# A transformer layer on one core: the batch loop written out, the first k parts sent by ScalarE's queue, layer norm scaled on GpSimd, and a new table of positions

## The chip, the cores and the metric

The kernel runs on one core of a Trainium2 chip. The metric is device microseconds (us) of one execution, the median of several runs. The engines are called as in the profile: PE is TensorE (PEld its weight loads), DVE is VectorE, ACT is ScalarE, POOL is GpSimd, and SP is SyncE, which here only issues DMAs.

## The reference

```python
xn = _layernorm(x)                      # x: 16 x 512 x 128, float32
x = x + attn(xn, Wqkv, Wout) + ffn_block(xn, ...)

# attn: 16 heads of 8
scores = einsum('bhqd,bhkd->bhqk', q, k) / sqrt(8)
e = exp(clip(scores - max(scores), -50, 50))
out = (e / (sum(e) + 1e-6)) @ v @ Wout.T

# ffn_block(src): a second attention, with rope on q and k, low-rank k and v
x = rmsnorm(src + attention(src) @ Wo) * norm1_w
shared = swiglu(x @ W_shared_in) @ W_shared_out
w = top 2 of 8 experts, of the group with the larger gate
routed = sum over e of (swiglu(x @ W1_shared) @ W2_experts[e]) * w[:, e]
return rmsnorm(x + shared + routed) * norm2_w
```

Both attentions are full: for every batch element and every one of 16 heads a 512 x 512 matrix of scores, twice.

## The kernel before, in words

One batch element is 512 rows in four tiles of 128. Its work is spread over several passes: pass `b` runs an even step and an odd step of 64 quarters each (`t` = 0 to 63, one quarter is one head's tile of 128 x 512 scores). In the even step PE makes the scores of the plain attention of element `b` (`score`, L551) and, beside them, the shifted scores of the rope attention of `b - 1` (`shift`, L566); in the odd step the rope scores of `b` and the shifted plain ones of `b`. DVE takes the negated maximum of every tile of scores (`maximum`, L851), ACT the exponential of every shifted tile (`weigh`, L694), and PE multiplies these weights with the values four quarters at a time (`value`, L586). In the odd step the weights are also clipped from both sides: three heads of four on POOL (`clip`, L1048, four tiles at once), the fourth on DVE in two halves (L859).

Everything else is a side job. PE's side jobs share one PSUM bank (`side_ps`): a job may start when the engine that reads the bank has emptied it. `EVEN` and `ODD` give the quarter at which PE issues each job, `AT` the quarter at which DVE or ACT does its part (their positions behind a job count from the job's quarter). POOL has no quarters: its functions `even` and `odd` list its work, and each piece waits for what it needs. All engines run in the order written; semaphores alone tie them together. The side jobs that matter here are:

- the layer norm of the next element: `bn_stats` and `bn_aggr` on DVE (L927, L932), then on POOL the variance plus epsilon and its power of -1/2 (`spread_of_x`, L1170, L1173), then the scaling of four tiles on DVE at quarters 59 to 62 of the even step (L937). PE transposes the result at quarter 0 of the odd step (`xnT`).
- q and k: PE multiplies, ACT and DVE and POOL split each into three bfloat16 parts (`part`, L954, `third` L1147). SP then lays the parts out for the matmuls: `place_qk` issues 24 DMAs per group of heads, 12 for q (L429) and 12 for k (L431). The first scores wait for all 24.
- the experts: eight matmul jobs `exp0` to `exp7` in the odd step (L658), which ACT scales into `spread` (L728) and POOL adds up (`mix`, L1110 to L1115).
- `divide` on POOL (L1133) gives the normalised heads, which PE multiplies with the output weights (`y_plain`, `y_rope`, L615). `place_v` (L1024) puts values where `value` reads them. `square_x1` on POOL and `mean_square` on DVE (L878) begin an RMS norm, `root` on POOL and `scale` on ACT go on with it, and `norm_weight` on POOL ends it.

`all_steps` runs the passes: -1 to 2 are written out, 3 to 14 are a loop on every engine, whose semaphore targets are computed in registers, and 15 to 18 are written out again.

Of the kernel before, what the change touches and what calls it, by code (L numbers as in the profile page):

```python
# [31 lines left out]
ALU = mybir.AluOpType  # L32
# [5 lines left out]
B, S, D = 16, 512, 128  # L38
H, DH = 16, 8
NT = S // 128  # L40
# [22 lines left out]
EVEN = [("v0", [1]), ("x1T", [3]), ("max_rope1", [5]), ("v1", [9]), ("gates", [12]), ("up0", [13]), ("down0", [18]),  # L63
        ("up1", [21]), ("down1", [26]), ("up2", [28]), ("down2", [33]), ("up3", [36]), ("down3", [41]),
        ("shared_out", [45]), ("max_plain0", [49]), ("y_plain", [53])]
ODD = [("xnT", [0]), ("q_plain", [4]), ("k_plain", [8]), ("max_plain1", [11]), ("exp0", [14]), ("exp1", [17]),
       ("exp2", [21]), ("exp3", [25]), ("exp4", [29]), ("exp6", [33]), ("exp5", [37]), ("y_rope", [40]),
       ("exp7", [46]), ("max_rope0", [49]), ("q_rope", [53]), ("k_rope", [56])]
# [7 lines left out]
AT = {"merge": 40, "invert": 28, "hi0": 6, "hi1": 7, "mid0": 11, "mid1": 16, "copy1": 18, "copy0": 52, "z": 33,  # L76
      "shares": 34, "top": 25, "square_x1": 44, "scale_x1": 50, "square_out": 7, "scale_out": 15, "stats": 40,
      "moments": 53, "norm": 59, "act_x1T": 0, "act_max_rope1": 1, "act_up": 1, "act_max_plain0": 1, "act_v": 1,
      "act_max_plain1": 1, "act_xnT": 1, "act_q_plain": 1, "act_q_plain_2": 3, "act_k_plain": 0,
      "act_k_plain_2": 3, "act_exp": 0, "act_max_rope0": 0, "dve_gates": 0, "dve_up": 2, "dve_down": 1,  # L80
      "dve_y_plain": 2, "dve_shared_out": 0, "dve_q_plain": 2, "dve_k_plain": 1, "dve_y_rope": 3, "dve_job": 1,
# [67 lines left out]
def layer_kernel(nc, x, wq, wkcT, wk, wvcT, wvp, wvr, wo, w_up, w_out, w2, w_gate, bias, norms, consts, out):  # L149
    ctx = ExitStack()  # L150
    with ctx:
# [229 lines left out]
        def all_steps(eng, even, odd, after_first=None):  # L381


            for b in range(-1, FIRST_LOOP):
                even(b)
                odd(b)
                if b == -1 and after_first:
                    after_first()
            with eng.Fori(FIRST_LOOP, LAST_LOOP + 1) as b:
                even(b)  # L390
                odd(b)
            for b in range(LAST_LOOP + 1, B + 3):
                even(b)
                odd(b)
# [5 lines left out]
        def _(sp):  # L400
# [16 lines left out]
            def place_qk(b, lag, a, gh):  # L417
# [8 lines left out]
                for t in range(TERMS):  # L426
                    for ab in range(2):
                        row, c = HALF * ab + 8 * t, 2 * gh + ab
                        sp.dma_start(qt[a][row:row + 8, 4 * gh:4 * gh + 4, :],  # L429
                                     q_parts[a][c:128:4, Q_PART[t], :]).then_inc(qk_landed[a][gh], 16)  # L430
# [848 lines left out]
```

## Time and profile before

| what | value |
|---|---|
| median of 3 runs | 2034.52 us (2024.22 to 2035.41) |
| profiled execution, its own time | 2030.97 us |
| its span, first to last instruction | 2028.7 us |
| mean granted TensorE clock | 0.971 |
| busy share of the span, PE / DVE / ACT / POOL | 91% / 81% / 71% / 56% |

Busy times count an engine's own instructions, not its waits, branches, semaphores or DMA issues. Matmuls overlap and their ends are modelled, so PE's 91% is not PE at its peak. The profiled execution's own time is 2.3 us longer than its span.

### The profile page before, as it was taken

To read this page: it belongs to the slowest core of one execution; us is meant where nothing else is said; L and a number is where in the kernel's file an instruction comes from. 1 tells how busy PE (TensorE), PEld (TensorE's weight loads), DVE (VectorE), ACT (ScalarE), POOL (GpSimd) and SP (SyncE) were. 2 spreads that over 40 slices of the span, in tenths; PEclk is the share of its full clock that TensorE was granted. 3 is DMA by queue.
4 is the path that set the end of the run, shared out by engine and by line. 5 is a ranking of instruction groups with operands and counts; after the bars stand their busy time and mean duration, and the time that the engine had idled before them with its cause. 6 is when DMAs were issued, how large, how long until landed. Compare 5 with 4: busy or idle time off the path is not lost.

```text
span 2028.7 us, 43912 instructions
## 1 busy us (share of the span) xinstructions
PE 1837.6 (91%) x10244; PEld 551.9 (27%) x10244; DVE 1642.4 (81%) x2805; ACT 1441.1 (71%) x3095; POOL 1129.9 (56%) x1695
## 2 busy tenths in 40 slices
PE   4888899999999999999999999999999999999964
PEld 1122222322222232222223232232223223222221
DVE  4999898979889897988989898888989798897110
ACT  1377677877777778777777777777777777777622
POOL 2253538476564837557483755648374664747244
PEclk9999999999999999999999999999999999999978
DMA  3112221212112221212222121222212121220100
GB/s 101 48 52 81 59 76 58 76 55 82 55 56 77 59 77 49 84 55 59 74 59 78 51 82 54 67 67 57 78 57 77 54 70 63 57 76 29 44 24 5
DMA packets 120255, 125.89 MB, mean 62 GB/s; under 512 B 35196, under 2 KB 86780, under 8 KB 119932
## 3 DMA queue, kind: packets, MB, share of 16 engines
q1 hardware_dynamic: 120072, 124.18, 20.2%
q14 instruction: 157, 1.29, 0.2%
q8 instruction: 26, 0.43, 0.1%
HBM read 29.11 MB, written 22.02 MB: 25 GB/s over the span
## 4 chain that ended last, share of the span: by engine, by line
PE 60%; DVE 20%; issue 10%; SPq 4%; ACT 3%; POOL 1%; DMA 1%; DVEq 1%; ACTq 0%; POOLq 0%
PE score_ps L551 16%; PE o_ps L586 15%; DVE negmax L851 14%; PE side_ps L658 12%; PE side_ps L645 6%; PE side_ps L627 3%; SPq L429 2%; SPq L431 2%; PE shift_ps L566 2%; PE side_ps L615 2%; PE side_ps L650 1%; PE side_ps L631 1%; DVE weights L859 1%; ACT weights L694 1%; PE side_ps L640 1%
## 5 line engine op out<-in xcount | busy, mean ns | idle before, releaser
L851 DVE TENSOR_REDUCE negmax<-score_ps 128x1 f32<-128x512 f32 x2048 | 1302.5, 682 | 215.5 <-PE score_ps L551 202.4
L694 ACT ACTIVATE weights<-shift_ps 128x512 f32<-128x512 f32 x2048 | 1120.3, 603 | 328.3 <-PE shift_ps L566 296.4
L551 PE MATMUL score_ps<-kt,qt 48*128 48x512 bf16 x2048 | 678.1, 396 | 94.8 <-DVE negmax L851 78.1
L566 PE MATMUL shift_ps<-qt,kt 51*128 51x512 bf16 x2048 | 671.4, 390 | 2.5 <-ACT weights L694 1.8
L586 PE MATMUL o_ps<-weights,vt 128*32 128x512 f32 x4096 | 556.6, 616 | 0.0
L1048 POOL TENSOR_SCALAR weights<-weights 128x2048 f32<-128x2048 f32 x192 | 364.3, 1897 | 225.9 <-ACT weights L694 213.1
L551 PEld LDWEIGHTS score_ps<-kt,qt 48*128 48x128 bf16 x2048 | 147.1, 94 | 886.6 <-DVE negmax L851 791.2
L658 PE MATMUL side_ps<-w_sb,hidden 128*128 128x512 f32 x512 | 255.2, 621 | 22.5 <-ACT spread L728 14.0
L728 ACT ACTIVATE spread<-side_ps,gate 128x128 f32<-128x128 f32 x512 | 159.5, 372 | 153.5 <-PE side_ps L658 153.5
L566 PEld LDWEIGHTS shift_ps<-qt,kt 51*128 51x128 bf16 x2048 | 152.1, 94 | 50.1 <-ACT weights L694 37.7
L645 PE MATMUL side_ps<-x1T,w_up_sb 128*128 128x512 f32 x256 | 152.4, 679 | 11.3 <-DVE hidden L896 5.6
L1110 POOL TENSOR_TENSOR two<-spread 128x256 f32<-128x256 f32 x128 | 97.5, 761 | 107.6 <-ACT spread L728 80.9
L859 DVE TENSOR_SCALAR weights<-weights 128x1024 f32<-128x1024 f32 x128 | 127.4, 996 | 0.0
L586 PEld LDWEIGHTS o_ps<-weights,vt 128*32 128x32 f32 x4096 | 81.4, 108 | 168.2 <-issue 161.9
L658 PEld LDWEIGHTS side_ps<-w_sb,hidden 128*128 128x128 f32 x512 | 87.0, 189 | 140.5 <-issue 62.4
L1113 POOL TENSOR_TENSOR one<-two 128x128 f32<-128x128 f32 x128 | 67.8, 529 | 10.0
L627 PE MATMUL side_ps<-xnT,wq_sb 128*128 128x512 f32 x96 | 60.5, 715 | 11.1 <-DVE q_rest L954 8.1
L1115 POOL TENSOR_TENSOR out_sb<-out_sb,one 128x128 f32<-128x128 f32 x128 | 63.4, 495 | 10.0
L1041 POOL TENSOR_TENSOR out_sb<-out_sb,norm_sb 128x512 f32<-128x512 f32 x16 | 20.3, 1268 | 81.2 <-ACT out_sb L738 81.2
L1133 POOL TENSOR_TENSOR headsT<-heads_raw,inv_wide 128x512 f32<-128x512 f32 x32 | 45.3, 1415 | 32.9 <-DMA inv_wide<-inv_rows 29.0
L896 DVE SCALAR_TENSOR_TENSOR hidden<-tanh,side_ps 128x512 f32<-128x512 f32 x64 | 43.6, 681 | 23.4 <-ACT tanh L779 23.4
L878 DVE TENSOR_REDUCE sums<-tanh 128x4 f32<-128x512 f32 x32 | 21.8, 680 | 48.5 <-POOL tanh L1152 39.0
(108 smaller groups left out, 1387.7 us busy)
## 6 DMA issues: line engine op xcount, KB each, us to landing
qt<-q_parts SPq DMA_DIRECT2D x768, 32.0 KB
kt<-k_parts SPq DMA_DIRECT2D x768, 32.0 KB
o_rows<-o_sb SPq DMA_DIRECT2D x64, 256.0 KB, 2.0
swung<-turned SPq DMA_DIRECT2D x64, 128.0 KB, 2.4
heads_raw<-o_rows SPq DMA_DIRECT2D x64, 128.0 KB
inv_wide<-inv_rows SPq DMA_DIRECT2D x32, 256.0 KB, 3.2
x_in<-in_x_dram SPq DMA_DIRECT2D x16, 256.0 KB, 2.9
xn_mid<-xn_new SPq DMA_DIRECT2D x16, 256.0 KB, 3.0
```

Source lines behind the costliest of these rows:

```text
L551: pe.matmul(score_ps[:, score_bank(a, t), :], qt[a][row:row + HROWS, slot, 128 * tile:128 * tile + 128], kt[a][row:row + HROWS, slot, :], ...
L566: pe.matmul(shift_ps[:, shift_bank(a, t), :], kt[a][row:row + HROWS + MROWS, slot, 128 * tile:128 * tile + 128], qt[a][row:row + HROWS + M ...
L586: mm = pe.matmul(o_ps[32 * j:32 * j + 32, :], vt[a][:, tile, 4 * (quad // 2) + j, 16 * ab:16 * ab + 32], weights[:, 4 * (quad % 2) + j, ti ...
L627: pe.matmul(to, w, xnT[:, :], start=True, stop=True).then_inc(side_full[at], 1)
L645: pe.matmul(to, w_up_sb[:, w, :], x1T[:, :], start=True, stop=True).then_inc(side_full[at], 1)
L658: mm = pe.matmul(to, hidden[:, 2 + c, 128 * tile:128 * tile + 128], w2_sb[:, c, 512 * e:512 * e + 512], start=(c == 0), stop=(c == 1))
L694: act.activation(weights[:, i % 8, tile, :], shift_ps[:, shift_bank(a, t), :], ACT.Exp, scale=SCALE).then_inc(weighed, 1)
L728: last = act.activation(spread[:, n % 2, e, :], bank(f"exp{n}")[:, 128 * e:128 * e + 128], ACT.Copy, scale=gate[:, n // 2, 4 * (n % 2) + e ...
L851: dve.tensor_reduce(negmax[:, i // 8, tile, i % 8:i % 8 + 1], score_ps[:, score_bank(a, t), :], AX.X, ALU.max, negate=True).then_inc(max_t ...
L859: dve.tensor_scalar(half, half, FLOOR, None, ALU.max).then_inc(clip_dve, 1)
L1048: pool.tensor_scalar(weights[:, i % 8], weights[:, i % 8], CEILING, FLOOR, ALU.min, ALU.max).then_inc(clip_pool, 1)
L1110: pool.tensor_tensor(two[:], spread[:, n % 2, 0:2, :], spread[:, n % 2, 2:4, :], ALU.add).then_inc(mixed, 1)
```

## The change

Five things are different.

1. `all_steps` writes out all passes -1 to 18; there is no loop.
2. The k parts of the plain attention of element 0 are issued by ACT, at the end of its odd step of pass -1: 24 DMAs, for both groups of heads. SP issues only the q parts there. ACT waits for the high, the middle and the low parts one after the other, where SP waits for all three before its first DMA.
3. The four scalings of the layer norm move from DVE to POOL, behind the power of -1/2.
4. POOL's lists have another order: in the even step `split_max` and `square_out` come ahead of `turn`, and the second half of the router ahead of `place_v` and `divide`; in the odd step `mix` 0, 2 and 4 come earlier and `divide` and `root` later among the clips; `third` takes q first.
5. The table has other numbers. Two of its lines:

```diff
-       "exp2", [21]), ("exp3", [25]), ("exp4", [29]), ("exp6", [33]), ("exp5", [37]), ("y_rope", [40]),
+       "exp2", [21]), ("exp3", [25]), ("exp4", [29]), ("exp5", [33]), ("exp6", [37]), ("y_rope", [40]),
...
-      "shares": 34, "top": 25, "square_x1": 44, "scale_x1": 50, "square_out": 7, "scale_out": 15, "stats": 40,
+      "shares": 36, "top": 27, "square_x1": 47, "scale_x1": 53, "square_out": 5, "scale_out": 16, "stats": 36,
```

Further, `moments` goes from 53 to 49, `v1` from 9 to 8, `gates` from 12 to 11, `k_plain` from 8 to 9, `max_rope0` from 49 to 50 and `k_rope` from 56 to 57; ACT reads the banks of `max_rope1`, `up0` to `up3` and `max_plain1` one quarter earlier; the rope parts `hi0`, `hi1` and `mid1` go from 6, 7 and 16 to 8, 11 and 24.

The code of items 1 to 3:

```diff
-            for b in range(-1, FIRST_LOOP):
+            for b in range(-1, B + 3):
                 even(b)
                 odd(b)
                 if b == -1 and after_first:
                     after_first()
-            with eng.Fori(FIRST_LOOP, LAST_LOOP + 1) as b:
-                even(b)
-                odd(b)
...
+        def place_term(eng, a, gh, t, ab, is_q):
+
+            row, c = HALF * ab + 8 * t, 2 * gh + ab
+            to, parts, part = (qt, q_parts, Q_PART) if is_q else (kt, k_parts, K_PART)
+            eng.dma_start(to[a][row:row + 8, 4 * gh:4 * gh + 4, :],
+                          parts[a][c:128:4, part[t], :]).then_inc(qk_landed[a][gh], 16)
...
+                        place_term(sp, a, gh, t, ab, True)
+                        if not (b + lag == 0 and a == PLAIN):
+                            place_term(sp, a, gh, t, ab, False)
...
+                    if t == UNIT - 1 and b == -1:
+                        for gh in range(2):
+                            for term in range(TERMS):
+                                if gh == 0 and term in (0, 2, 5):
+                                    act.wait_ge((hi_done, mid_done, lo_done)[K_PART[term]][PLAIN], 2)
+                                for ab in range(2):
+                                    place_term(act, PLAIN, gh, term, ab, False)
...
-                        if t == AT["norm"] + tile:
-                            if tile == 0:
-                                dve.wait_ge(rstd_done, cnt(b, 1, 1, 1))
-                                need(dve, mid_landed, cnt(b, 1, 16, 0))
-                            dve.tensor_scalar(xn_new[:, tile, :], x_in[:, tile, :], moments[:, tile, 0:1],
-                                              ln_rstd[:, tile:tile + 1], ALU.subtract, ALU.mult).then_inc(xn_done, 1)
...
+                    pool.wait_ge(rstd_done, cnt(b, 1, 1, 1))
+                    need(pool, mid_landed, cnt(b, 1, 16, 0))
+                    for tile in range(NT):
+                        pool.tensor_scalar(xn_new[:, tile, :], x_in[:, tile, :], moments[:, tile, 0:1],
+                                           ln_rstd[:, tile:tile + 1], ALU.subtract, ALU.mult).then_inc(xn_done, 1)
```

ACT's instructions at the start, before (ahead of the first exponentials; the numbers behind L are lines of each kernel's own file):

```order
L759 ACTIVATE q_parts<-q_rest 128x512
L753 ACTIVATE k_parts<-side_ps 128x512
L759 ACTIVATE k_parts<-k_rest 128x512
L717 ACTIVATE v_stage<-side_ps 128x512
L753 ACTIVATE q_parts<-roped 128x512
```

and now:

```order
L758 ACTIVATE q_parts<-q_rest 128x512
L752 ACTIVATE k_parts<-side_ps 128x512
L758 ACTIVATE k_parts<-k_rest 128x512
L394 DMA kt<-k_parts 8x4x512 x24
L716 ACTIVATE v_stage<-side_ps 128x512
L752 ACTIVATE q_parts<-roped 128x512
```

The 24 DMA issues stand between the last part of k and the copy of the first values.

DVE at the end of the even step of pass 2 and the start of its odd step, before:

```order
L932 BN_AGGR moments<-stats 128x2 x4
L851 TENSOR_REDUCE negmax<-score_ps 128x1 x2
L874 TENSOR_TENSOR res_new<-side_ps,res_new 128x512
L851 TENSOR_REDUCE negmax<-score_ps 128x1 x4
L937 TENSOR_SCALAR xn_new<-x_in,moments,ln_rstd 128x128
L851 TENSOR_REDUCE negmax<-score_ps 128x1
L937 TENSOR_SCALAR xn_new<-x_in,moments,ln_rstd 128x128
...
L851 TENSOR_REDUCE negmax<-score_ps 128x1 x8
L954 TENSOR_TENSOR q_rest<-side_ps,q_parts 128x512
```

and now:

```order
L938 BN_AGGR moments<-stats 128x2 x4
L857 TENSOR_REDUCE negmax<-score_ps 128x1 x5
L880 TENSOR_TENSOR res_new<-side_ps,res_new 128x512
L857 TENSOR_REDUCE negmax<-score_ps 128x1 x16
L954 TENSOR_TENSOR q_rest<-side_ps,q_parts 128x512
```

Nothing but maxima is left on DVE from `y_plain`'s sum to `q_plain`'s rest, and the moments come four maxima earlier.

POOL in the odd step of pass 2, from the clip of head 6 to the second norm's root, before:

```order
L1048 TENSOR_SCALAR weights<-weights 128x2048
L1110 TENSOR_TENSOR two<-spread 128x256
...
L1133 TENSOR_TENSOR headsT<-heads_raw,inv_wide 128x512
L1048 TENSOR_SCALAR weights<-weights 128x2048
L1110 TENSOR_TENSOR two<-spread 128x256
...
L1164 TENSOR_TENSOR tanh<-x 128x512
L1048 TENSOR_SCALAR weights<-weights 128x2048
L1032 TENSOR_SCALAR sums<-sums 128x4
L1035 TENSOR_TENSOR rms<-sums,minus_half 128x4
L1048 TENSOR_SCALAR weights<-weights 128x2048
```

and now:

```order
L1048 TENSOR_SCALAR weights<-weights 128x2048 x2
L1133 TENSOR_TENSOR headsT<-heads_raw,inv_wide 128x512
L1005 CAST max_parts<-negmax 128x8x4
...
L1164 TENSOR_TENSOR tanh<-x 128x512
L1048 TENSOR_SCALAR weights<-weights 128x2048
L1024 COPY vt<-v_stage 128x32x8 x2
L1032 TENSOR_SCALAR sums<-sums 128x4
L1035 TENSOR_TENSOR rms<-sums,minus_half 128x4
L1048 TENSOR_SCALAR weights<-weights 128x2048
```

`divide` (L1133) now stands behind two clips, those of heads 6 and 8, and the copy of the values stands between the squares of x1 with a clip and the root.

## Rows read from the trace of the kernel before

**Rows 1.** The page: each engine's busy us, share of the span, instructions.
```profile
PE 1837.6 (91%) x10244; PEld 551.9 (27%) x10244; DVE 1642.4 (81%) x2805; ACT 1441.1 (71%) x3095; POOL 1129.9 (56%) x1695
```

**Rows 2.** Windows: stretch, its length, busy time (instructions) of PE, PEld, DVE, ACT, POOL; PEclk; DMA.
```profile
0.00:37.00 37.00, 10.77 (x17) 3.77 (x18) 11.50 (x23) 5.64 (x12) 6.91 (x19) 1.00 0.37 113
238.50:353.10 114.60, 108.23 (x642) 31.66 (x642) 101.59 (x174) 88.56 (x189) 64.45 (x100) 0.99 0.22 65
353.10:1759.80 1406.70, 1329.02 (x7682) 406.81 (x7680) 1226.99 (x2100) 1075.92 (x2316) 847.81 (x1261) 0.99 0.22 65
1870.00:2028.70 158.70, 110.81 (x404) 37.02 (x402) 22.84 (x40) 64.19 (x160) 62.16 (x131) 0.84 0.07 24
```

**Rows 3.** Waits, whole span: who waited for whom, us in total, times, longest.
```profile
DVE negmax L851 <- PE score_ps L551: 202.4, 317, 8.3
...
DVE sums L878 <- POOL tanh L1164: 9.5, 16, 1.2
```

**Rows 4.** Timeline, two expert jobs of an odd step: start, length, engine, line, operation.
```profile
1012.86 1.98 PE L658 MATMUL side_ps<-w_sb,hidden 128*128 128x512 f32 x4
1016.85 1.98 PE L658 MATMUL side_ps<-w_sb,hidden 128*128 128x512 f32 x4
```

**Rows 5.** Timeline of DVE, the first and the last turn of the loop.
```profile
470.69 1.29 DVE L851 TENSOR_REDUCE negmax<-score_ps 128x1 f32<-128x512 f32 x2 [2.00 <-PE score_ps L551]
...
1643.22 1.29 DVE L851 TENSOR_REDUCE negmax<-score_ps 128x1 f32<-128x512 f32 x2 [1.78 <-issue]
```

**Rows 6.** Timeline of the start.
```profile
18.13 1.15 POOL L1147 TENSOR_TENSOR q_parts<-q_rest,q_parts 128x512 bf16<-128x512 f32 x1
...
19.39 0.72 SPq L429 DMA_DIRECT2D qt<-q_parts  x1
...
25.71 2.07 PE L627 MATMUL side_ps<-xnT,wkr_sb 128*128 128x512 f32 x2 [1.38 <-DVE turned L970]
...
28.43 0.68 DVE L970 TENSOR_TENSOR turned<-side_ps,const_sb 128x512 f32<-128x512 f32 x1
...
34.47 0.61 SPq L431 DMA_DIRECT2D kt<-k_parts  x1
...
37.45 1.29 DVE L851 TENSOR_REDUCE negmax<-score_ps 128x1 f32<-128x512 f32 x2 [8.34 <-PE score_ps L551]
```

**Rows 7.** The chain that ended last, in order of time, at the start.
```profile
34.47 2.29 DMA kt<-k_parts
```

**Rows 8.** Timeline of DVE, the end of an even step.
```profile
871.88 2.48 DVE L851 TENSOR_REDUCE negmax<-score_ps 128x1 f32<-128x512 f32 x4
874.27 0.34 DVE L937 TENSOR_SCALAR xn_new<-x_in,moments,ln_rstd 128x128 f32<-128x128 f32 x1
...
877.09 2.06 DVE L851 TENSOR_REDUCE negmax<-score_ps 128x1 f32<-128x512 f32 x3
```

**Rows 9.** Timeline of POOL, its first clip of the odd step after.
```profile
880.83 1.89 POOL L1048 TENSOR_SCALAR weights<-weights 128x2048 f32<-128x2048 f32 x1 [9.18 <-ACT weights L694]
```

**Rows 10.** Groups of POOL by line: shapes, count, busy us, mean ns, idle before.
```profile
L1048 POOL TENSOR_SCALAR weights<-weights 128x2048 f32<-128x2048 f32 x192 | 364.3, 1897 | 225.9 <-ACT weights L694 213.1 <-POOL out_sb L1115 5.4
L1113 POOL TENSOR_TENSOR one<-two 128x128 f32<-128x128 f32 x128 | 67.8, 529 | 10.0
```

**Rows 11.** The instructions of line 859: shortest, median, longest in ns.
```profile
L859 DVE TENSOR_SCALAR weights<-weights x128: 676/797/2381, 96.9 to 1870.7; 128x1024 f32<-128x1024 f32 x128
```

**Rows 12.** Timeline of POOL and DVE at quarter 49 of an odd step.
```profile
924.87 1.89 POOL L1048 TENSOR_SCALAR weights<-weights 128x2048 f32<-128x2048 f32 x1
925.24 2.08 DVE L859 TENSOR_SCALAR weights<-weights 128x1024 f32<-128x1024 f32 x1
```

**Rows 13.** Timeline of the same odd step around `y_rope`.
```profile
911.47 1.69 POOL L1133 TENSOR_TENSOR headsT<-heads_raw,inv_wide 128x512 f32<-128x512 f32 x1 [0.33 <-POOL out_sb L1115]
...
912.07 1.60 ACT L694 ACTIVATE weights<-shift_ps 128x512 f32<-128x512 f32 x3
...
916.32 1.15 PE L615 MATMUL side_ps<-wo_sb,headsT 128*128 128x128 f32 x8
```

More of the change, by code:

```diff
@@ L60 @@
 DEN = 8 * S // 128
-EVEN = [("v0", [1]), ("x1T", [3]), ("max_rope1", [5]), ("v1", [9]), ("gates", [12]), ("up0", [13]), ("down0", [18]),
+EVEN = [("v0", [1]), ("x1T", [3]), ("max_rope1", [5]), ("v1", [8]), ("gates", [11]), ("up0", [13]), ("down0", [18]),
         ("up1", [21]), ("down1", [26]), ("up2", [28]), ("down2", [33]), ("up3", [36]), ("down3", [41]),
         ("shared_out", [45]), ("max_plain0", [49]), ("y_plain", [53])]
-ODD = [("xnT", [0]), ("q_plain", [4]), ("k_plain", [8]), ("max_plain1", [11]), ("exp0", [14]), ("exp1", [17]),
-       ("exp2", [21]), ("exp3", [25]), ("exp4", [29]), ("exp6", [33]), ("exp5", [37]), ("y_rope", [40]),
-       ("exp7", [46]), ("max_rope0", [49]), ("q_rope", [53]), ("k_rope", [56])]
+ODD = [("xnT", [0]), ("q_plain", [4]), ("k_plain", [9]), ("max_plain1", [11]), ("exp0", [14]), ("exp1", [17]),
+       ("exp2", [21]), ("exp3", [25]), ("exp4", [29]), ("exp5", [33]), ("exp6", [37]), ("y_rope", [40]),
+       ("exp7", [46]), ("max_rope0", [50]), ("q_rope", [53]), ("k_rope", [57])]
 TABLE = {"even": EVEN, "odd": ODD}
@@ L75 @@
 LAG |= {f"{w}{n}": -2 for n in range(4) for w in ("up", "down")}
[L76 to L81 removed]
+AT = {"merge": 40, "invert": 28, "hi0": 8, "hi1": 11, "mid0": 11, "mid1": 24, "copy1": 18, "copy0": 52, "z": 28,
+      "shares": 36, "top": 27, "square_x1": 47, "scale_x1": 53, "square_out": 5, "scale_out": 16, "stats": 36,
+      "moments": 49, "act_x1T": 0, "act_max_rope1": 0, "act_up": 0, "act_max_plain0": 1, "act_v": 1,
+      "act_max_plain1": 0, "act_xnT": 1, "act_q_plain": 1, "act_q_plain_2": 3, "act_k_plain": 0,
+      "act_k_plain_2": 2, "act_exp": 0, "act_max_rope0": 0, "dve_gates": 0, "dve_up": 2, "dve_down": 1,
+      "dve_y_plain": 1, "dve_shared_out": 0, "dve_q_plain": 2, "dve_k_plain": 1, "dve_y_rope": 3, "dve_job": 1,
       "act_exp_gap": 1}
@@ L1184, in even @@
                 router(b, True)
+                third(b, 0, ROPE, 0, q_rest, q_parts)
                 third(b, 0, ROPE, 1, k_rest, k_parts)
-                third(b, 0, ROPE, 0, q_rest, q_parts)
                 split_max(b, "max_plain0")
+                router(b, False)
                 place_v(b, PLAIN)
                 divide(b, PLAIN)
-                router(b, False)
                 spread_of_x(b)
@@ L1197, in odd @@
                 clip(b, 2)
+                mix(b, 0)
+                third(b, 1, PLAIN, 0, q_rest, q_parts)
                 third(b, 1, PLAIN, 1, k_rest, k_parts)
-                third(b, 1, PLAIN, 0, q_rest, q_parts)
-                mix(b, 0)
                 mix(b, 1)
                 clip(b, 4)
+                mix(b, 2)
                 clip(b, 5)
-                mix(b, 2)
                 mix(b, 3)
+                mix(b, 4)
                 clip(b, 6)
-                mix(b, 4)
+                clip(b, 8)
                 divide(b, ROPE)
-                clip(b, 8)
+                split_max(b, "max_rope0")
                 mix(b, 5)
-                split_max(b, "max_rope0")
                 square_x1(b)
+                clip(b, 9)
+                place_v(b, ROPE)
+                root(b, -1, 0)
                 clip(b, 10)
-                root(b, -1, 0)
-                clip(b, 9)
                 mix(b, 6)
-                place_v(b, ROPE)
+                norm_weight(b, x1, 0, -1, x1_done)
                 mix(b, 7)
                 clip(b, 12)
-                norm_weight(b, x1, 0, -1, x1_done)
                 clip(b, 13)
```

12 lines of the change are left out of this document (2 added, 10 removed).

## The prediction

> **What bounds the kernel now.** I read the page first, then windows by stage, then the waits, then timelines of the places that the change touches. PE is busy for 91% of the span and DVE for 81% [rows 1], so neither is the bound throughout. The windows [rows 2] part the run into a start of 37 us, in which DVE works for 11.5 us only, the filled passes, and a tail of 158.7 us. The twelve passes of the loop take 1406.7 us, or 117.2 us each, with 1227.0 / 12 = 102.2 us of DVE's work. So DVE stands still for 15.0 us of a loop pass. What it waits for is a score from PE: 202.4 us in all, most of DVE's idle time in the passes [rows 3].
>
> The two halves of a pass have different limits. In the odd step, from quarter 14 to 46, the expert jobs follow each other every 1016.85 - 1012.86 = 3.99 us [rows 4]. One takes 1.98 us, and four scores, four shifts and a value fill the rest, so there PE ends last, and an instruction less on DVE buys nothing. In the even step, and at both ends of the odd one, DVE goes from one maximum to the next without a gap [rows 8]: there each instruction taken from DVE shortens the pass. The loop's own turn is a third thing: DVE stands still for 2.00 us at the first and 1.78 us at the last of eleven turns [rows 5], while the step from even to odd shows no gap of that kind.
>
> **The change part by part.** The sum is made against the profiled execution's own time, 2031.0 us; it lies 3.5 us below the median of the runs, and I add nothing for that.
>
> *The loop.* Pass 2 is already written out and holds all work of a loop pass but the end of an element, of which DVE has one sum of squares, 102.2 - 101.6 = 0.7 us [rows 2]. It took 114.6 us. A loop pass, less that sum, took 117.2 - 0.7 = 116.5 us. So the loop costs 1.9 to 2.0 us a pass, and the gaps at the turns [rows 5] account for nearly all of it; the rest I put down to registers computed ahead of waits. For twelve passes: -23.6 us. The ends of this term: -21 us if only the gaps go (eleven of 1.8 us, and a smaller one at each end), and -31 us if the whole difference of 117.2 to 114.6 is the loop's.
>
> *The start.* SP begins the 24 DMAs at 19.39 us, when POOL's last low part is done (18.13 + 1.15), and issues the last at 34.47 us [rows 6]: 15.1 us for 23 steps, 0.656 us each. The last lands 2.29 us after its issue [rows 7], and DVE's first maximum starts at 37.45 us. With k on ACT's queue SP has 12 left. They start some 1.1 us earlier: POOL took k's low part first, as soon as ACT's middle part was there, 1.15 us ahead of 18.13, and with q out of the way before it, k's ends at 17.0 + 1.15 = 18.2 us. The last of them is issued at 18.2 + 11 x 0.656 = 25.4 us and lands by 27.7 us. ACT is done with k at that 17.0 us and issues at the same pace, 12 until 24.9 us. ACT had nothing to do before the first values, so its 24 issues hide there; they end at about 33 us, and the copy of the first values behind them waits until then, which PE does not need before the second pair of values. Then the other chain ends last: PE makes k of the rope attention until 25.71 + 2.07 = 27.8 us, and DVE is busy with it until 28.43 + 0.68 = 29.1 us [rows 6]. So the first maximum moves from 37.45 to 29.1 us: -8.3 us. The ends are -9 us, and 0 if two queues share one issuer, so that each DMA takes twice the time.
>
> *The layer norm.* On DVE four maxima take 2.48 us, 0.62 each; from the first scaling at 874.27 to 877.09 us there are three maxima and four scalings [rows 8], so the scalings cost 2.82 - 3 x 0.61 = 1.0 us of an even step. Fifteen even steps have them: -15.0 us. On POOL four instructions of 128 x 128 come after the power. No row shows this form there; the nearest are 529 ns for a sum of that shape and 1897 ns for 2048 elements of a scaling, which is 0.12 us per 128 elements without the instruction's own start [rows 10]. So four cost 0.5 to 2.1 us; I take 1.5 us, nearer the shape than the operation. They lie in POOL's gap: from the power to the next step's first clip it stands still for 9.18 us [rows 9]. Without that cover they would delay `xnT` on PE and count in full.
>
> Clips of DVE beside a POOL instruction are longer: line 859 takes 676 ns at least and 2381 ns at most [rows 11], and at quarter 49 it ends 0.5 us after the POOL clip that it ran into [rows 12]. The Trainium skill ("SBUF — State Buffer", "Who interferes with whom") says that the two engines share one pair of ports, that whichever comes first keeps it for its whole instruction, and that a reduction never asks for it. By the rows the moved scalings meet only maxima and a sum that reads PSUM, so the sum stays -15.0 us; by the rule it is the same here, but it speaks against every new meeting of a POOL instruction with a DVE clip, which is a rival below.
>
> *The new positions.* They take nothing away. DVE waited for the square of x1 at quarter 44 sixteen times, 9.5 / 16 = 0.6 us each [rows 3], which the move to 47 ends; at quarter 49 the POOL clip of 1.89 us costs DVE 2.08 - 0.68 = 1.4 us [rows 12], and the new order puts a root there instead, with a clip close behind. Against that `divide` now stands behind the clip of head 8, whose last weights are there only at about 912.6 us, after the first of ACT's three [rows 13]: 912.6 + 1.9 + 1.7 = 916.2 us, where `y_rope` starts at 916.32 us. That cover is 0.1 us; if it goes, PE waits. In the even step `divide` waits for the router's second half, which starts with the shares at quarter 36; some ten quarters later it is done, ahead of `y_plain` at 53. I take -0.7 us for each of 14 passes, -10 us. The ends are -30 us (both stalls go, and a little more) and +10 us (the stall at 49 stays and `divide` is late).
>
> **Sum:** 2031.0 - 23.6 - 8.3 - 15.0 - 10 = 1974 us. The tail of 158.7 us, in which no layer norm, clip or q and k is left, stays as it is.
>
> **The rivals.** *DVE's relief is not handed on.* If PE ends last in the even step as soon as DVE is shorter, only the loop and the start pay: 2031.0 - 23.6 - 8.3 = 1999 us. For it speaks PE's busy share, 111 of 117 us in a loop pass [rows 2]; against it the even step's maxima without a gap [rows 8]. Chance 0.15.
>
> *The order pays more.* If both stalls of the odd step go in full and a clip or two in the even step too, 2 us a pass come instead of 0.7: 14 x 1.3 = 18 us more, 1956 us or less. Chance 0.17.
>
> *Clips run into clips: slower.* DVE has eight half clips a pass, and by [rows 11] each can cost up to 1.7 us more than its least. If POOL's new order puts a long instruction ahead of most of them, the pass grows by up to 8 x 1.4 = 11 us. The gain to be undone is 57 us, or 4 us a pass over 14: three more halves fully blocked, outside the stretch where PE ends last. That rule of the Trainium skill would do it only where POOL comes first. Five of the eight halves lie outside that stretch, one was blocked before. Chance 0.03, 2040 us or more.
>
> *The written-out program starves.* If the engines wait for instructions once a pass as they do at a turn, the loop's 23.6 us stay: 1998 us. Pass 2 speaks against it, since it ran written out without such a gap. Chance 0.04.
>
> **How the numbers follow.** My forecast has the rest, 0.61. The likeliest time is 1974 us. The range of 1942 to 2002 us takes in both ends of the positions and the loop, and the first, second and fourth rival; left out are the slower rival and the far ends, some 0.15. About half a per cent, 10 us, is what a measurement can tell from no change. Faster by more than that: 0.94. Within it: 0.03, the first or fourth rival with a late `divide` on top. Slower: 0.03.
>
> **What would show it.** In the profile after: no idle of 1.8 us on DVE at the start of passes 4 to 15, and 115 us or less for each; the first maximum near 29 us; 24 ACT issues from 17 to 33 us; no L937 on DVE, and four POOL scalings of 0.3 to 0.5 us well ahead of `xnT`; at quarter 49 a DVE clip of less than 1 us. Wrong would be a PE wait for `headsT` or `xn_new`, DVE idle in the even step in place of the scalings, or gaps named as issue at regular places.

## The result, and the profile after

The changed kernel takes 1971.85 us, the median of four runs (1966.30 to 1975.54), where the kernel before takes 2030.69 us beside it (2024.22 to 2035.41). The ratio is 0.971 with an interval of 0.967 to 0.975: faster, and 2.2 us below the 1974 us forecast. The profiled execution took 1971.31 us, its span 1969.5 us. As the experiments show, two terms of the forecast's sum were wrong by 13 and 15 us, in opposite directions.

The page's busy time, share of the span and instructions of each engine, which answers to [rows 1]:

```profile
PE 1798.6 (91%) x10244; PEld 526.8 (27%) x10244; DVE 1633.5 (83%) x2741; ACT 1446.3 (73%) x3095; POOL 1180.6 (60%) x1759
```

The 64 scalings have gone over from DVE to POOL, as the counts show, yet DVE's busy time fell by 9 us only.

The windows of the kernel after: the start, pass 2, passes 3 to 14 and the tail, as [rows 2] have them for before.

```profile
0.00:32.20 32.20, 11.21 (x18) 3.77 (x18) 7.75 (x19) 5.64 (x12) 10.09 (x23) 1.00 0.46 136
227.10:340.40 113.30, 108.55 (x641) 31.67 (x640) 101.73 (x170) 88.92 (x189) 69.05 (x104) 0.98 0.22 66
340.40:1701.60 1361.20, 1292.45 (x7681) 381.89 (x7680) 1226.51 (x2052) 1081.26 (x2316) 884.38 (x1308) 1.00 0.23 68
1815.20:1969.50 154.30, 109.14 (x403) 37.17 (x401) 20.85 (x39) 64.18 (x160) 60.71 (x130) 0.84 0.07 24
```

The twelve passes take 1361.2 us, 113.4 each in place of 117.2: 45.5 us of the 59.2 by which the span is shorter. Look at DVE in that row. Its work is 1226.51 us, where [rows 2] have 1226.99, although 48 scalings left it. They took 0.34 us each [rows 8], 16 us; other instructions of DVE became longer by as much, above all two groups (of the whole span: count, busy us, mean ns, idle before), whose mean was 996 and 508 ns before:

```profile
L865 DVE TENSOR_SCALAR weights<-weights 128x1024 f32<-128x1024 f32 x128 | 137.0, 1071 | 0.0
...
L873 DVE TENSOR_SCALAR den<-den 128x64 f32<-128x64 f32 x16 | 16.7, 1041 | 0.0
```

The clips grew by 9.6 us and the sums of denominators by 8.5 us over the whole span, by 10.7 and 7.2 us in the twelve passes alone. So what the passes gained is idle time: 15.0 us a pass before, 134.7 / 12 = 11.2 us now.

The timeline of the start, which answers to [rows 6]:

```profile
6.65 3.13 POOL L1177 TENSOR_SCALAR xn_new<-x_in,moments,ln_rstd 128x128 f32<-128x128 f32 x4
...
18.68 17.34 ACTq L394 DMA_DIRECT2D kt<-k_parts  x24
...
20.63 8.87 SPq L394 DMA_DIRECT2D qt<-q_parts  x12
...
32.21 1.29 DVE L857 TENSOR_REDUCE negmax<-score_ps 128x1 f32<-128x512 f32 x2 [4.35 <-PE score_ps L550]
```

The first maximum starts 5.2 us earlier, not 8.3. The four scalings take 3.13 us on POOL, and everything behind them is late. A DMA of q or k is issued every 8.87 / 12 = 0.74 and 17.34 / 24 = 0.72 us while two queues issue, against 0.656 us from SP alone.

The waits, whole span, of which the first answers to [rows 3]; and the timeline of POOL and DVE at quarters 49 and 50 of an odd step, which answers to [rows 12]:

```profile
DVE negmax L857 <- PE score_ps L550: 160.2, 299, 4.4
...
PEld shift_ps L565 <- DMA qt<-max_rows: 7.3, 7, 1.5
...
PE shift_ps L565 <- DMA qt<-max_rows: 5.3, 7, 1.2
```

```profile
894.90 0.69 DVE L865 TENSOR_SCALAR weights<-weights 128x1024 f32<-128x1024 f32 x1
895.71 1.89 POOL L1048 TENSOR_SCALAR weights<-weights 128x2048 f32<-128x2048 f32 x1
896.10 2.05 DVE L865 TENSOR_SCALAR weights<-weights 128x1024 f32<-128x1024 f32 x1
```

DVE waits 42 us less for scores. There is a wait that the kernel before does not have: PE's shifts, seven times, for rows of maxima that a DMA writes. And the stall of a DVE clip beside a POOL clip has not gone: it moved from the half at quarter 49 to the half at quarter 50.

### The profile page after: what moved, and what is told of

It is laid out like the page before. It is cut to its first block, busy times and chain, and to the rows that moved or that the text cites. A ratio compares the mean times of both kernels' runs of the same rounds, so it can differ in the third digit from the quotient of the medians.

```text
span 1969.5 us, 33956 instructions
## 1 busy us (share of the span) xinstructions
PE 1798.6 (91%) x10244; PEld 526.8 (27%) x10244; DVE 1633.5 (83%) x2741; ACT 1446.3 (73%) x3095; POOL 1180.6 (60%) x1759
## 4 chain that ended last, share of the span: by engine, by line
PE 55%; DVE 27%; SPq 7%; issue 4%; DMA 3%; ACT 3%; POOL 1%; POOLq 0%; ACTq 0%; DVEq 0%
DVE negmax L857 18%; PE score_ps L550 15%; PE o_ps L585 13%; PE side_ps L657 13%; SPq L394 6%; PE side_ps L644 4%; DVE weights L865 2%; PE side_ps L626 2%; PE side_ps L630 2%; PE side_ps L614 1%; DMA res_old<-res_new 1%; PE shift_ps L565 1%; PE side_ps L649 1%; DVE hidden L902 1%; PE side_ps L600 1%
## 5 line engine op out<-in xcount | busy, mean ns | idle before, releaser
L550 PE MATMUL score_ps<-kt,qt 48*128 48x512 bf16 x2048 | 670.0, 394 | 74.6 <-DVE negmax L857 55.7
L565 PE MATMUL shift_ps<-qt,kt 51*128 51x512 bf16 x2048 | 655.8, 387 | 8.5 <-DMA qt<-max_rows 5.3
L865 DVE TENSOR_SCALAR weights<-weights 128x1024 f32<-128x1024 f32 x128 | 137.0, 1071 | 0.0
L778 ACT ACTIVATE tanh<-side_ps 128x512 f32<-128x512 f32 x64 | 38.7, 605 | 36.0 <-PE side_ps L644 36.0
L1113 POOL TENSOR_TENSOR one<-two 128x128 f32<-128x128 f32 x128 | 58.2, 455 | 10.0
L644 PEld LDWEIGHTS side_ps<-x1T,w_up_sb 128*128 128x128 f32 x256 | 39.7, 196 | 69.5 <-DVE hidden L902 36.0
```

Of the source, the lines that this page charges most:

```text
L550: pe.matmul(score_ps[:, score_bank(a, t), :], qt[a][row:row + HROWS, slot, 128 * tile:128 * tile + 128], kt[a][row:row + HROWS, slot, :], ...
L565: pe.matmul(shift_ps[:, shift_bank(a, t), :], kt[a][row:row + HROWS + MROWS, slot, 128 * tile:128 * tile + 128], qt[a][row:row + HROWS + M ...
L644: pe.matmul(to, w_up_sb[:, w, :], x1T[:, :], start=True, stop=True).then_inc(side_full[at], 1)
L865: dve.tensor_scalar(half, half, FLOOR, None, ALU.max).then_inc(clip_dve, 1)
```

## The experiments

### Each part alone, put into the kernel before

Four kernels, timed on one chip beside the kernel before (2033.68 us). First the loop:

```diff
-            for b in range(-1, FIRST_LOOP):
+            for b in range(-1, B + 3):
                 even(b)
                 odd(b)
...
-            with eng.Fori(FIRST_LOOP, LAST_LOOP + 1) as b:
...
-            for b in range(LAST_LOOP + 1, B + 3):
...
```

> The kernel before with all passes written out and nothing else changed. My sum: 23.6 us less than the kernel before, about 2007 us, with no idle of 1.8 us on DVE at the start of passes 4 to 15. If only the gaps at the turns go: 21 us less. If the registers computed ahead of waits cost as much again in the odd step: 31 us less. If the written-out program starves for instructions: no gain.

Measured: 2004.28 us, ratio 0.987 (0.984 to 0.990), which is 27 us less. Next, the keys of pass 0 by ACT's queue:

```diff
+                        place_term(sp, a, gh, t, ab, True)
+                        if not (isinstance(b, int) and b + lag == 0 and a == PLAIN):
+                            place_term(sp, a, gh, t, ab, False)
...
+                                    place_term(act, PLAIN, gh, term, ab, False)
```

> The kernel before with the first k parts on ACT's queue alone. My sum: DVE's first maximum at 29 us in place of 37.45, 8.3 us less in time. The rival, from the changed kernel's own start: with two queues each issue takes 0.72 to 0.74 us, not 0.656, so that SP's last q part lands near 30 us; 7 us less. If the two queues share one issuer fully: no gain.

Measured: 2027.11 us, ratio 0.997 (0.995 to 0.999), 5.5 us less; the first maximum stands at 31.90 us, later than either figure that was expected. SP begins only at 19.58 us, as POOL still takes k's low part ahead of q's here, and with two queues a DMA goes out every 0.72 to 0.73 us. Then the norm:

```diff
-                        if t == AT["norm"] + tile:
...
-                            dve.tensor_scalar(xn_new[:, tile, :], x_in[:, tile, :], moments[:, tile, 0:1],
...
+                    pool.wait_ge(rstd_done, cnt(b, 1, 1, 1))
+                    need(pool, mid_landed, cnt(b, 1, 16, 0))
+                    stand(pool)
+                    for tile in range(NT):
+                        pool.tensor_scalar(xn_new[:, tile, :], x_in[:, tile, :], moments[:, tile, 0:1],
```

> The kernel before with the four scalings of the layer norm on POOL alone; moments stay at quarter 53, the loop stays. My sum, with the 0.79 us that one scaling takes on POOL in the changed kernel: 15 even steps 1.0 us shorter, and the start 2.0 us longer (3.13 us on POOL for 1.12 us on DVE, with everything waiting): 13 us less, about 2018 us. If DVE's relief is not handed on, as PE ends last: 2 us more, about 2033 us.

Measured: 2028.97 us, ratio 0.999 (0.997 to 1.001): 2.4 us less, which can't be told from nothing. Its trace says where the relief went. By the starts of the steps' first maxima, means of passes 3 to 13, the even step takes 52.91 us in place of 53.62, the odd step 64.40 in place of 63.66, and the very first maximum comes 2.4 us later, at 39.88 us. Last, the table and GpSimd's order:

```diff
-EVEN = [("v0", [1]), ("x1T", [3]), ("max_rope1", [5]), ("v1", [9]), ("gates", [12]), ("up0", [13]), ("down0", [18]),
+EVEN = [("v0", [1]), ("x1T", [3]), ("max_rope1", [5]), ("v1", [8]), ("gates", [11]), ("up0", [13]), ("down0", [18]),
...
             def even(b):
+                split_max(b, "max_rope1")
+                square_out(b)
                 turn(b, 0)
-                split_max(b, "max_rope1")
...
```

> The kernel before with the new table and the new order of POOL's lists alone; loop, norm on DVE and k on SP stay. My sum: 10 us less. What the changed kernel leaves to it when the other terms are as summed: 16 us less, 4 of them in the tail, about 2015 us. If the new positions only pay together with the shorter DVE or the missing loop: no gain or a loss.

Measured: 2008.21 us, ratio 0.988 (0.985 to 0.990), 25 us less, more than either figure that was expected.

By the ratios the four give 27 + 5.5 + 2.4 + 25 = 60 us, and the whole change 0.029 x 2030.7 = 59 us. So the parts add, as far as intervals can tell that come to some 10 us for the four together, and the sum of the forecast can be held against them term by term.

### What became of the norm's 15 us

The groups by line give the price of a scaling on either engine (columns as above): of the kernel after, then of the first experiment below, in which DVE has the norm back.

```profile
L1177 POOL TENSOR_SCALAR xn_new<-x_in,moments,ln_rstd 128x128 f32<-128x128 f32 x64 | 50.2, 796 | 1.7
```

```profile
L943 DVE TENSOR_SCALAR xn_new<-x_in,moments,ln_rstd 128x128 f32<-128x128 f32 x64 | 21.5, 340 | 1.7 <-POOL ln_rstd L1179 1.7
```

In POOL's gap the slower scaling costs the passes nothing: PE waits for `xn_new` only at the start. What does cost is a wait at the border of the even and the odd step. It is shown in pass 11 of the kernel after, where it is long (in six of passes 3 to 13 DVE stands for 0.2 us or less there), first on SP's queue, then on POOL, SP, PE and DVE:

```profile
1277.59 0.51 SPq L505 DMA_DIRECT2D res_old<-res_new  x1
1282.18 0.33 SPq L508 DMA_DIRECT2D res_new<-in_x_dram  x1
1282.83 0.69 SPq L394 DMA_DIRECT2D qt<-q_parts  x1
```

```profile
1298.21 0.61 SPq L394 DMA_DIRECT2D kt<-k_parts  x1
...
1298.94 1.55 SPq L441 DMA_DIRECT2D qt<-max_rows  x2
...
1301.99 0.39 PE L565 MATMUL shift_ps<-qt,kt 51*128 51x512 bf16 x1 [1.08 <-DMA qt<-max_rows]
...
1303.32 2.48 DVE L857 TENSOR_REDUCE negmax<-score_ps 128x1 f32<-128x512 f32 x4 [1.61 <-PE score_ps L550]
```

SP copies `res_new` to `res_old` and may not reload `res_new` until that copy has landed: it stands for 4 us. Behind it in its order are 24 DMAs of q and k (the first and the last are shown) and only then the rows of maxima that PE's first shift of the odd step needs. The odd step of this pass begins at 1301.0 us. The rows are late, PE waits, and DVE waits for PE. In the kernel before PE never waits for them. With the norm's move alone it does, and so it does with the loop alone written out and the norm still on DVE (us in all, times, longest):

```profile
PE shift_ps L566 <- DMA qt<-max_rows: 4.3, 12, 1.1
```

```profile
PE shift_ps L560 <- DMA qt<-max_rows: 4.1, 7, 1.1
```

So the rows were just in time in the kernel before, and a shorter even step or a shorter pass makes them late. If this reading is right, the norm on DVE should cost nothing in the kernel after, and SP's copy written earlier should set its gain free. Three kernels and a control, on one chip beside the kernel before (2028.68 us). First the kernel after with the norm back on DVE:

```diff
+                        if t == AT["norm"] + tile:
+                            if tile == 0:
+                                dve.wait_ge(rstd_done, cnt(b, 1, 1, 1))
...
-                        pool.tensor_scalar(xn_new[:, tile, :], x_in[:, tile, :], moments[:, tile, 0:1],
...
```

> The kernel after, with the four layer-norm scalings of each pass back on VectorE at quarter 59 of the even step; loop, key transfers and order as in after. Theory one (the relief is not handed on: the odd step's first shift waits for max rows that SP writes only behind 24 transfers of rows, so what the even step gains at its last quarters is idle again at quarter 1 of the odd step, while the start pays 2 us for the slower scalings on GpSimd): within 3 us of after, 1970 to 1975 us, with the start 2 us shorter and the VectorE idle before the odd step's second maximum gone. Theory two (the prediction's sum: 15 steps of 1.0 us saved, only hidden in the run of the norm alone by something else): 1983 to 1988 us.

Measured: 1973.01 us, ratio 0.972 (0.970 to 0.974). By its time that is theory one; the forecast's own sum would have 1983 us or more. But DVE's idle time that theory one wanted gone is only halved, from 0.72 to 0.33 us a pass at the odd step's first two maxima, and PE still waits for the rows with the norm on DVE, so the norm's move is not all that makes them late:

```profile
PE shift_ps L565 <- DMA qt<-max_rows: 4.2, 6, 1.1
```

The even step takes 53.59 us in this run and 52.91 in the kernel after, the odd step 60.34 and 60.59 (all means of passes 3 to 13). Then the kernel after with SP's copy moved:

```diff
                     sp.dma_start(x_in[:], x[b + 1]).then_inc(x_landed, 16)
+                if live(b, -2):
+                    hold(final_done, cnt(b, -2, 1, 0))
+                    taken(sp, b + (-1), "y_plain")
+                    stand(sp)
+                    sp.dma_start(res_old[:], res_new[:]).then_inc(res_moved, 16)
                 widen(b, PLAIN)
...
-                if live(b, -2):
-                    hold(final_done, cnt(b, -2, 1, 0))
...
```

> The kernel after, with one block of SP's even step written earlier: the copy of res_new to res_old stands behind the load of x_in, ahead of the two copies of the denominators, so that the 24 transfers of the rope rows and the max rows behind them no longer wait for that copy to land. Theory one (SP's queue sets the start of the odd step): the max rows are issued 3 to 4 us earlier, the waits of the shifts for the max rows, 5.3 us in all, and the 0.6 us idle of VectorE at quarter 1 of the odd steps go, 8 to 10 us in 15 steps less at most: 1961 to 1967 us. Rival (the odd step is held at quarter 1 by TensorE's own pace or by the bank copies, and the wait for the rows is only the last of several): within 2 us of after, 1970 to 1974 us.

Measured: 1960.38 us, ratio 0.967 (0.965 to 0.969): 12.6 us below the run before it on the same chip, which has the norm on DVE, and 8.5 us below the changed kernel by the ratios; 0.6 us beyond theory one's figures. SP's queue and DVE in the same pass 11, whose odd step begins at 1294.28 us; then the instructions of PE's shifts (shortest, median and longest in ns; what they waited for, us and times):

```profile
1264.26 0.51 SPq L501 DMA_DIRECT2D res_old<-res_new  x1
...
1287.66 1.53 SPq L441 DMA_DIRECT2D qt<-max_rows  x2
...
1288.64 8.96 DVE L857 TENSOR_REDUCE negmax<-score_ps 128x1 f32<-128x512 f32 x14
```

```profile
L565 PE MATMUL shift_ps<-qt,kt x2048: 372/386/631, 73.9 to 1854.0; 51*128 51x512 bf16 x187
...
  DMA qt<-max_rows: 0.9, 2
```

The rows are issued 6.6 us ahead of the odd step in place of 2.1 us, and DVE goes over the border with 14 maxima without a gap. The same move beside the norm's move alone, in the kernel before, and by itself:

```diff
+                    sp.dma_start(res_old[:], res_new[:]).then_inc(res_moved, 16)
                 widen(b, PLAIN)
...
-                    sp.dma_start(res_old[:], res_new[:]).then_inc(res_moved, 16)
...
```

> The kernel before, with the norm's scalings on GpSimd and SP's copy of res_new to res_old written earlier. Theory one (SP's queue took back what the norm's move gained, about 0.8 us in each of 15 steps): 10 to 13 us less than with the norm's move alone, 2016 to 2021 us. Rival (something else holds the odd step's start): as the norm's move alone, 2026 to 2031 us.

> The kernel before with SP's copy of res_new to res_old written earlier and nothing else: the control. There VectorE's four scalings at quarters 60 to 63 of the even step cover the max rows' transfer, and the waits of TensorE for the rows come to 0.4 us in all, so both theories give within 2 us of the kernel before, 2029 to 2036 us. If it is over 5 us faster, the queue cost the kernel before as well, and the two runs with the norm's move show less of the move than they seem to.

Measured: 2025.39 us, ratio 0.999 (0.997 to 1.000), and for the control 2033.77 us, 1.001 (1.000 to 1.003). The control is as both theories have it, though the 0.4 us of waits that its expectation names are in no row of the kernel before. The other misses theory one's figures and lies at the edge of the rival's: 5.7 us below the control by the ratios, and no lower than the norm's move without the copy. Its trace does have the wait for the rows all but gone:

```profile
PE shift_ps L566 <- DMA qt<-max_rows: 0.5, 1, 0.5
```

DVE's idle time at the first two maxima of an odd step is 0.04 us in the kernel before, 0.86 with the norm moved and 0.22 with the copy moved too (means of passes 3 to 13). So the queue does hold the odd step back there. But in the kernel with the loop and the old positions the gain is not shown to arrive in the time, and what holds it there was not settled.

### Which half of the new order brings the 25 us

Two kernels: the kernel after with GpSimd's order of before, and with the table of before (2029.61 us for the kernel before on that chip; by the four parts, both old would be 1995 to 1996 us, an estimate that no run tried). The tables differ, beyond the positions named ahead of the prediction, in `z` (33 and 28) and by one quarter in ACT's second reading for `k_plain` and DVE's reading of `y_plain`.

```diff
             def even(b):
-                split_max(b, "max_rope1")
-                square_out(b)
                 turn(b, 0)
+                split_max(b, "max_rope1")
                 turn(b, 1)
+                square_out(b)
...
```

> The kernel after, with GpSimd's old order in both steps and the new table of positions. The order and the table together were worth about 25 us. Theory one (the table's positions, by which TensorE's side jobs and ACT's bank copies meet fewer waiting quarters, carry the gain, and GpSimd's order only follows): within 6 us of after, 1970 to 1978 us. Rival (GpSimd's order carries it, by where its clips and mixes stand against VectorE's clips and the weights' buffers): 15 to 25 us slower, 1987 to 1997 us. Third (each needs the other): above 1997 us.

```diff
-ODD = [("xnT", [0]), ("q_plain", [4]), ("k_plain", [9]), ("max_plain1", [11]), ("exp0", [14]), ("exp1", [17]),
+ODD = [("xnT", [0]), ("q_plain", [4]), ("k_plain", [8]), ("max_plain1", [11]), ("exp0", [14]), ("exp1", [17]),
...
```

> The kernel after, with the old table of positions and GpSimd's new order: the other half. Theory one (the table carries the gain): 15 to 25 us slower than after, 1987 to 1997 us, with the idle time of VectorE at quarters 12 to 18 of the odd step back at the values of before. Rival (GpSimd's order carries it): within 6 us of after, 1970 to 1978 us. Third (each needs the other): above 1997 us.

Measured: 2002.21 us, ratio 0.986 (0.984 to 0.988), and 1991.92 us, 0.982 (0.979 to 0.984). The first lies in the third's range; the second, taken alone, in theory one's, which the first excludes. Against the ratio of the changed kernel, 0.971, giving up the order costs 30 us and giving up the table 22 us, where both together are worth 25. So neither half alone is worth more than some 7 us either way. The windows of the even and the odd step of pass 8 say why, of the kernel after, of the new table with GpSimd's old order, then of the old table with its new order:

```profile
908.38:961.21 52.83, 51.06 (x326) 16.25 (x326) 50.72 (x92) 42.39 (x84) 27.46 (x57) 1.00 0.26 80
961.21:1021.07 59.86, 56.24 (x318) 15.51 (x317) 51.51 (x80) 47.77 (x109) 46.29 (x53) 1.00 0.21 58
```

```profile
918.59:973.20 54.61, 51.46 (x326) 16.26 (x327) 50.99 (x93) 42.74 (x84) 28.34 (x57) 1.00 0.24 77
973.20:1033.05 59.85, 56.22 (x318) 15.46 (x317) 50.95 (x80) 47.81 (x109) 45.39 (x53) 1.00 0.20 58
```

```profile
916.41:968.96 52.55, 51.06 (x326) 16.42 (x327) 50.17 (x93) 42.01 (x84) 27.15 (x57) 1.00 0.26 80
968.96:1030.69 61.73, 58.10 (x318) 15.78 (x317) 51.70 (x79) 47.71 (x109) 46.86 (x53) 0.97 0.20 56
```

With the new order, the table shortens the odd step from 61.73 to 59.86 us and leaves the even step nearly as it is. But it moves DVE's sum of squares of `out_sb` from quarter 7 to quarter 5 of the even step, and that needs GpSimd's `square_out` first; in the old order, behind two `turn`s, this comes too late, and the even step takes 54.61 us in place of 52.83. DVE's wait with the new table and the old order:

```profile
925.70 0.69 DVE L884 TENSOR_REDUCE sums<-tanh 128x4 f32<-128x512 f32 x1 [1.58 <-POOL tanh L1152]
```

And one place where the table does its work, quarter 15 of the odd step, old table and then new: DVE waits 1.31 and 0.78 us for the same score. There PE waits with the old table until ACT has emptied the bank of `max_rows`, 4.8 us in 14 times; with the new one PE's matmuls show no such wait.

```profile
981.93 0.69 DVE L857 TENSOR_REDUCE negmax<-score_ps 128x1 f32<-128x512 f32 x1 [1.31 <-PE score_ps L550]
```

```profile
985.51 0.69 DVE L857 TENSOR_REDUCE negmax<-score_ps 128x1 f32<-128x512 f32 x1 [0.78 <-PE score_ps L550]
```

```profile
PE side_ps L657 <- ACT max_rows L702: 4.8, 14, 0.8
```

### Two further steps

On the same chip, both with SP's copy moved. The first norm on DVE again, since only the start pays for POOL's slower scalings:

```diff
-                    for tile in range(NT):
+                    for tile in range(NT if b > -1 else 0):
...
+                        if t == AT["norm"] + tile and b == -1:
```

> The kernel after with SP's copy of res_new written earlier, and the four scalings of the first pass's norm alone back on VectorE; the other fifteen norms stay on GpSimd. If the scalings on GpSimd cost the start the 2.0 us that the trace shows (3.13 us there against 1.12 us on VectorE), the first maximum comes at 30.1 to 30.3 us in place of 32.1, and the time is 2 us less than with the SP change alone, 1956 to 1961 us. Rival (the start is bound by the transfers of the key rows, which ACT issues at its own pace): the first maximum stays at 32 us and the time within 1 us.

Measured: 1956.65 us, ratio 0.965 (0.963 to 0.967), 4 us below the kernel without it by the ratios, with the first maximum at 30.15 us. And on top of it GpSimd's clip of weights 10 ahead of the values and the root:

```diff
                 clip(b, 9)
+                clip(b, 10)
                 place_v(b, ROPE)
                 root(b, -1, 0)
-                clip(b, 10)
```

> The kernel of the run before with one GpSimd instruction moved: its clip of weights 10 stands directly behind clip 9, ahead of the two copies of the values and of the root, so that it ends before VectorE's two clips at quarters 49 and 50 begin. Theory (the change did not remove the clash of two clips, it moved it: VectorE's clip at quarter 50 takes 1.88 us beside GpSimd's, 0.7 us alone): that clip falls to 0.7 to 0.8 us, and of the 1.1 us in each of 16 odd steps 0.4 to 1.0 us reaches the end, 6 to 16 us less: 1942 to 1952 us. Rival (VectorE has idle time a few quarters on, and the root and the first scaling of x1 come 1.9 us later): the clip falls, the time stays within 4 us or rises.

Measured: 1946.27 us, ratio 0.959 (0.956 to 0.961), 10.4 us below the run before it. This is the fastest version, some 25 us below the changed kernel by the ratios. Its windows, passes 3 to 14 and the tail, under the same two of the run before it:

```profile
338.90:1691.10 1352.20, 1287.33 (x7680) 380.42 (x7680) 1227.17 (x2052) 1081.89 (x2316) 885.63 (x1309) 1.00 0.23 68
1800.50:1954.40 153.90, 107.32 (x403) 36.53 (x401) 21.85 (x39) 64.54 (x160) 61.83 (x130) 0.85 0.07 24
```

```profile
339.10:1673.70 1334.60, 1287.20 (x7682) 381.79 (x7682) 1208.84 (x2053) 1078.37 (x2316) 885.58 (x1309) 1.00 0.23 69
1780.70:1944.50 163.80, 115.23 (x403) 38.43 (x401) 21.86 (x39) 64.62 (x160) 63.88 (x131) 0.80 0.07 23
```

The clips at quarters 49 and 50, in pass 7, take 0.76 and 0.68 us. The second took 2.05 us in the kernel after, not the 1.88 that the expectation names:

```profile
882.93 0.76 DVE L865 TENSOR_SCALAR weights<-weights 128x1024 f32<-128x1024 f32 x1
...
884.22 0.68 DVE L865 TENSOR_SCALAR weights<-weights 128x1024 f32<-128x1024 f32 x1
```

The twelve passes lose 17.6 us, and DVE's busy time in them 18.3 us: the stall is handed on in full, 1.5 us a pass. Then the tail is 9.9 us longer in this trace, once. At its head POOL is still at its last clips, and PE waits for the rows of maxima that POOL splits after them:

```profile
1778.73 6.59 POOL L1054 TENSOR_SCALAR weights<-weights 128x2048 f32<-128x2048 f32 x3 [0.22 <-POOL out_sb L1121]
...
1786.79 0.58 PE L607 MATMUL side_ps<-ident_bf,max_parts 128*24 128x128 bf16 x4 [2.88 <-POOL max_parts L1019]
```

```profile
1785.00:1790.00 5.00, 3.21 (x14) 0.66 (x14) 0.69 (x1) 1.62 (x3) 3.46 (x8) 0.68 0.02 6
1790.00:1795.00 5.00, 5.00 (x22) 1.76 (x18) 0.00 (x0) 2.06 (x4) 0.00 (x0) 0.50 0.14 55
1795.00:1800.00 5.00, 5.00 (x14) 1.55 (x17) 0.87 (x2) 2.39 (x5) 0.00 (x0) 0.50 0.00 0
```

Behind that wait of 2.88 us the granted clock falls to 0.50, which is 1.2 GHz, in the last two of these windows. That the clip's move costs the tail its 9.9 us is not shown: in the run with the copy moved alone, where PE waits 0.56 us at this place, a window of 0.50 follows as well, and the tail takes 161.8 us.

## Why the prediction came out where it did

*The loop* (-23.6, ends -21 and -31) was right: 27 us, with an interval of 21 to 33. Taking a written-out pass of the same kernel as the price of a pass without a loop held, and the rival of the starving program fell.

*The start* (-8.3, ends -9 and 0) had the right mechanism and the wrong last chain. It gave 5.2 us in the whole change. The forecast let SP's twelve q DMAs begin at 18.2 us and go out every 0.656 us. They begin at 20.63 us, since the norm's slower scalings stand ahead of q itself (2.0 us, as the run with the first norm on DVE shows), and they go out every 0.74 us. With the first norm on DVE the first maximum still comes at 30.15 us in place of 29.1, as SP's last q part lands last. So two steps failed: the norm's move and the start were treated as two terms with nothing between them, and SP's pace alone was taken for its pace beside a second queue.

*The layer norm* (-15.0) is where the forecast failed in kind. Alone it was worth 2.4 us, and in the kernel after nothing that the runs can tell. What failed is "there each instruction taken from DVE shortens the pass". The even step did become shorter, by 0.7 us and not 1.0. With the norm's move alone the odd step became longer by as much, because SP's DMAs for its first shift had been just in time. In the kernel after, the move makes the odd step 0.25 us longer and the start, once, 2.0 us; there the rows are late even with the norm on DVE. The prediction asked who else waits in the even step, but not which transfer is due at its end. So the first rival, that DVE's relief is not handed on, was true of this term, though by SP's queue and not by PE. The price on POOL was outside the bounds given, too (0.5 to 2.1 us for four; it is 3.13 us): neither of the two rows had this form. POOL's gap hid that in the passes.

With the queue out of the way and the first norm on DVE the kernel lies (0.972 - 0.965) x 2030 = 14 us below the one with every norm on DVE. Of that, 15 x 0.7 = 10 us would be the norm's if the even steps' gain came through whole, which is an estimate; part is probably the queue's own, since the one with every norm on DVE waits for the rows too. The kernel with SP's copy moved and every norm on DVE was not run, so how the 14 us divide stays open.

*The positions* (-10, ends -30 and +10) were worth 25 us, inside the ends but far from the value taken. The forecast looked for two stalls by name. One, the square at quarter 44, went; the other, the clip at quarter 49, only moved by a quarter, and still cost 1.5 us a pass until an instruction of GpSimd was moved by hand. Most of the gain came from the middle of the odd step, where the forecast looked for nothing because PE ends last: with the positions alone DVE's idle time in quarters 8 to 39 falls from 8.0 to 5.8 us a pass (means of passes 3 to 13). PE ends last there, but at quarter 15 it waits for its side jobs' bank, and the new table ends that wait; for the rest of the stretch the cause is not shown. The rival "the order pays more" had the size, not this way. `divide` behind the clip of head 8, feared as late, made no wait that counts.

*The tail*, held fixed, is 4.4 us shorter, which is part of the positions' 25 if it is theirs. It came out at 161.8 and 153.9 us in two kernels here with the same instructions in it, at a mean clock of 0.80 and 0.85, so whose it is stays open.

So that the sum came within 2.2 us of the measured time is luck: 12.6 us too much on the norm and 3 us too much on the start met 15 us too little on the positions and 3 us too little on the loop, the last of which lies within that run's interval.

*The shared ports.* At quarter 50 the DVE clip that begins 0.39 us behind a POOL clip ends 0.55 us behind it and takes 2.05 us; with that POOL clip moved ahead it takes 0.68 us. The Trainium skill ("SBUF — State Buffer", "Who interferes with whom") says that whichever engine comes first keeps the shared ports for its whole instruction; the trace agrees. The prediction had used that rule for one rival only, and it would have named one of the two best steps beyond the change.

## What to carry to other kernels

Before counting what a busy engine is relieved of, ask what is due at the end of that stretch and by how much it is early: here a transfer at the end of SP's order was in time only because the even step and the pass were longer, and writing one copy earlier in that order brought 8.5 us by the ratios (0.971 to 0.967). Test the parts of a change one at a time even where the sum is right, since two wrong terms can cancel. And a new position on one engine and the order of the engine that feeds it have to move together: either half alone was, by an estimate, within 7 us of nothing.

## What had not been expected of the hardware

- A scaling of 128 x 128 with two per-partition operands takes 796 ns on POOL and 340 ns on DVE; an addition of that shape takes POOL 529 ns [rows 10].
- With SP and ACT both issuing, each issues a small DMA every 0.72 to 0.74 us, where SP alone took 0.656 us: the second queue made the rate of issue 1.8 times as high, not twice.
- One wait of 2.88 us of PE at the head of the tail was followed by a granted clock of 0.50 for over 10 us; in another run a wait of 0.56 us at that place was followed by a window of 5 us at 0.50 as well.
